# Media attention with p normalised on POOL before its transpose, values stationary, and a new order of steps

## The chip, the cores and the metric

One NeuronCore of a Trainium2 chip runs the whole program. The metric is the device time of one execution in microseconds (us); lower is better. Times of before and after are medians of several runs of the same program.

## The reference

Sixteen rows of 128 tokens and 256 features go through four layers. Layer 0 is a gated cross attention over a memory, layer 1 a decoder block (self attention, cross attention, two-expert MLP). Layers 2 and 3 are alike and are the ones that the change touches. Cut to their core:

```python
def _L2_xattn_ref(x, media, media_mask, ln_q_g, ln_q_b, Wq, Wkv, Wo, attn_gate, ...):
    HEADS = 16; DIM_HEAD = 64; INNER = HEADS * DIM_HEAD
    qn = layernorm(x, ln_q_g, ln_q_b)
    q = qn @ Wq * DIM_HEAD ** (-0.5)
    k, v = jnp.split(media @ Wkv, 2, axis=-1)
    ...
    sim = jnp.einsum('bhid,bhjd->bhij', q, k)
    sim = jnp.where(media_mask[:, None, None, :], sim, neg_inf)
    attn = jax.nn.softmax(sim, axis=-1)
    out = jnp.einsum('bhij,bhjd->bhid', attn, v)
    x = x + jnp.tanh(attn_gate) * (out.reshape(...) @ Wo)
    h = layernorm(x, ln_ff_g, ln_ff_b)
    return x + jnp.tanh(ff_gate) * (jax.nn.gelu(h @ W1, approximate=False) @ W2)
```

Per row and layer the media attention has 16 heads of 64 features, 128 queries and 128 keys.

## The kernel before

The program is seven phases, one after the other: layer 0, layer 1's attention, layer 1's MLP, and for layers 2 and 3 each an attention phase (3 and 5) and a feed-forward phase (4 and 6). A phase runs over the 16 rows in four iterations of two units (A and B) of two rows. All activations stay on the chip.

The order of the work is written out by hand. Each phase has a function that returns one list of steps (`steps_attn2`, L236, for the media phases); every engine walks the same list and executes the part of each step that is its own, strictly in that order, with semaphores between engines. `weave` (L137) puts side steps at the ends of numbered slots. `here` marks a step of this iteration, `ahead` one of the next iteration that is done early.

The steps of a media attention phase, by the names in the code:
- `norm_q`, `scale_q`: statistics on VectorE (L1182), their rstd on POOL (`to_rstd`, L1601: a sum and a power), the scaled rows on VectorE (L1215).
- `nT2`: transposes of them on TensorE, widened by ScalarE into xn and rounded into xT (L1499), the low half on VectorE (L1329). `q2`: the queries, each a product of high and low halves (12 matmuls), copied out by ScalarE.
- `k2`, `v2`: keys (copied out by VectorE, L1315) and values (copied out by ScalarE, L1547) from the context in ctxT. With each head's 64 values stands a column of ones that `zero` (POOL, L1655) writes once.
- `scores`: for a pair of groups (2 x 4 heads) two mask matmuls and sixteen records of 64-row matmuls that alternate between the halves of the array (L887). VectorE takes the negative maximum of each group (L1256), ScalarE the four exps of each (L1464) into one of four `p` buffers.
- `turn`: four TensorE transposes of p (L906), copied out by VectorE into one of two `pT` buffers (L1157 by way of L1261).
- `values`: pT is stationary, v moves (64 columns and the ones, L910); VectorE takes the reciprocal of the ones' column and multiplies (L1264) into o.
- `oT2`: four TensorE transposes of o (L1040), rounded by ScalarE into oT2; `oT2_low`: the low half on VectorE (L1335). `wo`: 48 matmuls of high and low halves (L1045); `end` adds to x (L1353).

In `attention` (L117) the scores of a pair stand in every second slot, `turn` is two slots behind and `values` three. norm_q and scale_q of the next iteration stand one to a slot. Every step with a result in PSUM takes the next of the eight banks in turn (L340); before it writes, TensorE waits until the bank's last holder was emptied (`take`, L1098, `EMPTIED`, L296). A softmax table load precedes the first exp of an iteration of the loop.

Of the kernel before, what the change touches and what calls it, by code (L numbers as in the profile page):

```python
# [30 lines left out]
P = 128  # L31
# [3 lines left out]
ROWS = 2  # L35
# [27 lines left out]
P_RING = 4  # L63
PT_RING = 2
# [52 lines left out]
def attention(streams):  # L117

    groups = [(kind, u, b, g) for kind, u in streams for b in range(ROWS) for g in range(GROUPS)]
    slots = []
    for i in range(len(groups) + SKEW_O):
        slot = []
        if i < len(groups) and groups[i][0] != "media":
            slot += here(("scores",) + groups[i])
        elif i < len(groups) and i % 2 == 0:
            slot += here(("scores",) + groups[i], ("scores",) + groups[i + 1])
# [107 lines left out]
def steps_attn2(norms, pre):  # L236
    def low(u):
        return here(*[("oT2_low", u, b, j) for b in range(ROWS) for j in range(2)])

    n = ROWS * GROUPS  # L240
    end = 2 * n + SKEW_O - 1
    a, b = (here(*[("oT2", u, b, j) for b in range(ROWS) for j in range(2)]) for u in range(UNITS))
    return weave(attention([("media", A_), ("media", B_)]),
                 (here(*pre_attn2(B_)), 0, n - 2),
                 (a, n, n + SKEW_O),
                 (low(A_), n + 1, n + SKEW_O + 1),
                 (here(("wo", A_), ("end", A_)), n + SKEW_O + 2, n + SKEW_O + 2),
                 (ahead(*norms), n, n + 3),
                 (b[0:3], end - 3, end - 1),
                 (low(B_)[0:2], end - 2, end - 1),  # L250
                 (ahead(*pre[:-3]), n + SKEW_O + 1, end - 1),
                 (ahead(*pre[-3:-2]), end, end),
                 (b[3:], end, end),
                 (ahead(*pre[-2:]), end, end),
                 (low(B_)[2:], end, end),
# [3 lines left out]
def steps_ff2(norms, pre):  # L259
# [41 lines left out]
class Phase:  # L301


    def __init__(self, index, before):
# [29 lines left out]
        self.place[("zero",)] = 0  # L334
        self.of_kind["zero"] = 0
# [4 lines left out]
        self.bank = {s: i % BANKS for i, s in enumerate(jobs)}  # L340

# [18 lines left out]
def between(ph):  # L360
# [15 lines left out]
    if ph.index in (3, 5):  # L376


        if ph.index == 3:
# [4 lines left out]
            steps[at:at] = last + [(ph, 0, ("zero",))]  # L384
# [21 lines left out]
for _k, _e in (("cv", "mm"), ("v2", "mm"), ("mem", "mm"), ("gate0", "mm"), ("out0", "fused"), ("qk", "sum"), ("nT2", "mm"), ("nT", "mm"), ("up1", "mm"), ("up1", "h")):  # L406
# [3 lines left out]
def build(nc, dram, out):  # L410
    with ExitStack() as ctx:
# [46 lines left out]
        p_ring = [sb_twin(f"p{i}", [P, BANK]) for i in range(P_RING)]  # L458
        pT_ring = [sb_twin(f"pT{i}", [P, BANK]) for i in range(PT_RING)]
# [115 lines left out]

        def head_width(kind):
            return {"self": HD1, "cross": HDC, "media": HD2}[kind]

        def v_view(kind, u):

            w = head_width(kind) + 1
# [3 lines left out]
        def head_of(kind, g, j):  # L585

            return g // 2 * 2 * QUAD + 2 * j + g % 2 if kind == "media" else g * QUAD + j
# [31 lines left out]
        def out_of(kind, u, b, g):  # L619

            w = head_width(kind)
            if kind == "media":
                pairs = o[u][:, b * INNER + g // 2 * BANK:b * INNER + (g // 2 + 1) * BANK]
                return pairs.rearrange("p (m s w) -> p m s w", m=QUAD, s=2)[:, :, g % 2, :]
# [147 lines left out]
        def _(pe):  # L772
# [133 lines left out]
            def turn_p(ph, it, s, bank):  # L906
                pe.wait_ge(*after(ph, it, ("scores",) + s[1:], "exp"))
                turn(s, ph.bank[s], [p_ring[ph.place[s] % P_RING][:, j * P:(j + 1) * P] for j in range(QUAD)])

            def values(ph, it, s, bank):  # L910
                kind, u, b, g = s[1:]
                pe.wait_ge(*after(ph, it, ("turn",) + s[1:], "copied"))
                if (b, g) == (0, 0) and kind == "media":
                    if ph.index == 3:
                        pe.wait_ge(sems["zero", "done"], 1)
                if (b, g) == (0, 0):
                    pe.wait_ge(*after(ph, it, {"self": ("v1", u), "cross": ("cv", u), "media": ("v2", u, ROWS - 1, 1)}[kind], "copied"))
                w = head_width(kind) + 1
                for j in range(QUAD):
                    t = mm(bank[:, j * w:(j + 1) * w], pT_ring[ph.place[s] % PT_RING][:, j * P:(j + 1) * P],  # L920
                           v_view(kind, u)[:, b, head_of(kind, g, j), :], True, True)
# [232 lines left out]
        def _(dve):  # L1154
# [105 lines left out]

            def turn(ph, it, s, bank):  # L1261
                copy(ph, it, s, pT_ring[ph.place[s] % PT_RING][:, :], bank[:, :])

# [89 lines left out]
            def end(ph, it, s, bank):  # L1353
# [14 lines left out]
                else:  # L1368
# [7 lines left out]
                          scale_mlp=scale, scale_q=scale, scale_ff=scale, qk=qk, scores=scores, turn=turn,  # L1376
# [43 lines left out]
        def _(act):  # L1420
# [43 lines left out]
            def scores(ph, it, s, bank):  # L1464
                i = ph.place[s]
                act.wait_ge(*after(ph, it, s, "max"))

                before, back = ph.earlier(("turn",) + s[1:], P_RING)
                act.wait_ge(*after(ph, it, before, "copied", back))
                for j in range(QUAD):  # L1470
# [290 lines left out]
```

## Time and profile before

| what | us |
|---|---|
| median of 3 runs | 1693.32 (1692.87 to 1697.88) |
| the profiled execution | 1686.46 |
| its span on the core | 1684.4 |
| busy of the span: TensorE, VectorE, ScalarE, POOL | 1552.4, 967.5, 668.8, 246.7 |

The media attention phases lie at about 800 to 1140 us and 1242 to 1570 us of the span. In the rows, PE is TensorE, PEld its weight loads, DVE VectorE, ACT ScalarE. A timeline row gives the start, the time it took, the engine, the line, the operation with its output and inputs, and how many instructions were merged into the row. Matmuls are pipelined and their ends modelled, so the distance between two starts says what a step cost. A fp32 matmul is two records, a transpose one.

### The profile page before, as it was taken

To read this page: it belongs to the slowest core of one execution; us is meant where nothing else is said; L and a number is where in the kernel's file an instruction comes from. 1 tells how busy PE (TensorE), PEld (TensorE's weight loads), DVE (VectorE), ACT (ScalarE), POOL (GpSimd) and SP (SyncE) were. 2 spreads that over 40 slices of the span, in tenths; PEclk is the share of its full clock that TensorE was granted. 3 is DMA by queue.
4 is the path that set the end of the run, shared out by engine and by line. 5 is a ranking of instruction groups with operands and counts; after the bars stand their busy time and mean duration, and the time that the engine had idled before them with its cause. 6 is when DMAs were issued, how large, how long until landed. Compare 5 with 4: busy or idle time off the path is not lost.

```text
span 1684.4 us, 31094 instructions
## 1 busy us (share of the span) xinstructions
PE 1552.4 (92%) x11106; PEld 1339.0 (79%) x11106; DVE 967.5 (57%) x2163; ACT 668.8 (40%) x1773; POOL 246.7 (15%) x346
## 2 busy tenths in 40 slices
PE   5879899899899899999889999998999999899899
PEld 4747677667667679999778878887988878788799
DVE  2646655646646675676274646564655555647554
ACT  1314334434424462222454444443336353535332
POOL 0134324324324300000000000000100000000010
PEclk9989999999999889999999999999999999999999
DMA  3203000000000020000100000002000000000000
GB/s 144 69 13 107 4 1 3 3 0 3 3 0 1 1 82 1 0 0 1 53 5 4 3 3 3 1 1 82 0 33 25 4 3 3 3 0 1 1 25 26
DMA packets 13224, 30.20 MB, mean 18 GB/s; under 512 B 2400, under 2 KB 8800, under 8 KB 12512
## 3 DMA queue, kind: packets, MB, share of 16 engines
q1 hardware_dynamic: 13152, 29.23, 4.9%
q8 instruction: 47, 0.77, 0.2%
q14 instruction: 25, 0.20, 0.0%
HBM read 27.13 MB, written 2.10 MB: 17 GB/s over the span
## 4 chain that ended last, share of the span: by engine, by line
PE 77%; DVE 10%; issue 6%; ACT 3%; POOL 2%; DMA 0%; DVEq 0%; SPq 0%; ACTq 0%; POOLq 0%
PE bank L774 69%; PE bank L787 8%; DVE nmax L1258 2%; DVE pT L1157 2%; DVE stats L1187 1%; ACT p L1472 1%; DVE xn L1233 1%; POOL kbd L1652 1%; DVE xn L1237 1%; POOL rstd L1619 1%; DVE o_rounded L1342 0%; ACT hT L1423 0%; DVE aggr L1192 0%; DVE xn L1235 0%; DMA p<-in_media 0%
## 5 line engine op out<-in xcount | busy, mean ns | idle before, releaser
L1472 ACT ACTIVATE p<-bank,nmax 128x128 f32<-128x128 f32 x1024 | 285.4, 375 | 394.3 <-DVE nmax L1258 393.9
L774 PE MATMUL bank<-v,pT 128*128 128x65 f32 (+2 forms) x2048 | 258.1, 263 | 46.1 <-issue 25.0
L774 PEld LDWEIGHTS bank<-v,pT 128*128 128x128 f32 x2048 | 252.3, 194 | 54.0 <-issue 42.3
L1258 DVE TENSOR_REDUCE nmax<-bank 128x4 f32<-128x512 f32 x256 | 170.1, 686 | 161.7 <-PE bank L774 161.4
L774 PE MATMUL bank<-w_ff_rounded,hT_rounded 128*128 128x256 f32 x944 | 218.4, 287 | 0.8 <-DVE kbd L1320 0.8
L774 PE MATMUL bank<-kbd,hT 64*128 64x128 f32 (+1 forms) x1280 | 205.1, 342 | 5.0 <-ACT hT L1423 3.9
L787 PEld LDWEIGHTS bank<-consts,p 128*128 128x128 f32 x1040 | 125.4, 143 | 100.4 <-issue 79.5
L774 PE MATMUL bank<-xT_rounded,w_ff_rounded 128*128 128x256 f32 x864 | 196.8, 286 | 4.5 <-issue 3.0
L1157 DVE COPY pT<-bank 128x512 f32<-128x512 f32 x256 | 174.6, 682 | 34.8 <-PE bank L787 34.3
L774 PE MATMUL bank<-xn_rounded,w_ff_rounded 128*128 128x256 f32 x608 | 172.9, 284 | 0.0
L787 PE MATMUL bank<-consts,p 128*128 128x128 f32 x1040 | 161.6, 278 | 7.5 <-ACT p L1432 5.0
L774 PEld LDWEIGHTS bank<-w_ff_rounded,hT_rounded 128*128 128x128 f32 x944 | 165.3, 195 | 1.2 <-DVE kbd L1320 1.2
L774 PEld LDWEIGHTS bank<-xT_rounded,w_ff_rounded 128*128 128x128 f32 x864 | 149.5, 193 | 5.5 <-issue 5.5
L1652 POOL TENSOR_TENSOR kbd<-hT,consts 128x1024 f32<-128x1024 f32 x64 | 121.1, 1913 | 82.3 <-ACT hT L1423 82.3
L774 PEld LDWEIGHTS bank<-kbd,hT 64*128 64x128 f32 (+1 forms) x1280 | 114.8, 192 | 16.9 <-issue 10.8
L1614 POOL TENSOR_TENSOR ms<-aggr,eps 128x2 f32<-128x2 f32 x32 | 8.2, 255 | 757.4 <-DVE aggr L1192 757.4
L1423 ACT ACTIVATE o<-bank 128x512 f32<-128x512 f32 x96 | 57.2, 596 | 152.4 <-PE bank L774 148.4
L774 PEld LDWEIGHTS bank<-xn_rounded,w_ff_rounded 128*128 128x128 f32 x608 | 117.6, 193 | 0.0
L1423 ACT ACTIVATE hT<-bank 128x512 f32<-128x512 f32 (+1 forms) x136 | 76.6, 564 | 86.7 <-PE bank L774 81.8
L774 PE MATMUL bank<-xT_rounded,kbd_rounded 128*128 128x256 f32 x352 | 100.5, 286 | 0.0
L774 PE MATMUL bank<-w_ff_rounded,o_rounded 128*128 128x256 f32 x352 | 99.5, 283 | 0.0
L1370 DVE SCALAR_TENSOR_TENSOR x_all<-bank,tgates,x_all 128x512 f32 (+1 forms) x32 | 24.0, 751 | 130.7 <-PE bank L774 130.7
(147 smaller groups left out, 2798.8 us busy)
## 6 DMA issues: line engine op xcount, KB each, us to landing
ctxT<-in_ctxT SPq DMA_DIRECT2D x32, 128.0 KB, 2.4
w_ff<-in_w1b SPq DMA_DIRECT2D x6, 640.0 KB, 6.6
w_att<-in_w2a SPq DMA_DIRECT2D x1, 3072.0 KB, 10.6
w_att<-in_w3a SPq DMA_DIRECT2D x1, 3072.0 KB, 10.3
w_att<-in_w1a SPq DMA_DIRECT2D x1, 2432.0 KB, 12.3
hT<-in_xT SPq DMA_DIRECT2D x8, 256.0 KB, 3.1
o<-in_x SPq DMA_DIRECT2D x8, 256.0 KB, 3.1
w_ff<-in_w2b SPq DMA_DIRECT2D x1, 2048.0 KB, 7.4
```

The lines of the kernel that those rows point to most:

```text
L774: return pe.matmul(dst, lhsT, rhs, start=first, stop=last)
L787: t = pe.transpose(bank[:, i * P:(i + 1) * P], src, ident[:])
L1157: dve.tensor_copy(dst, src).then_inc(sems[s[0], "copied"], 1)
L1187: t = dve.bn_stats(stats[:, u, b, :], of(b))
L1233: t = dve.tensor_scalar(xn[u][:, b, e:e + 1, :], x_b, rstd[:, u, b, e:e + 1], None, ALU.mult)
L1237: t = dve.tensor_scalar(xn[u][:, b, 0:1, :], x_b, aggr[:, u, b, 0:1], rstd[:, u, b, 0:1], ALU.subtract, ALU.mult)
L1258: dve.tensor_reduce(nmax[:, ph.place[s] % P_RING, :], bank[:, :].rearrange("p (h t) -> p h t", h=QUAD), AX_X, ALU.max, negate=True).then_i ...
L1370: t = dve.scalar_tensor_tensor(out=x_u, in0=r, scalar=tgates[:, n:n + 1], in1=x_u, op0=ALU.mult, op1=ALU.add)
L1423: act.activation(dst, src, func, scale=scale).then_inc(sems[s[0], event], 1)
L1472: t = act.activation(p_ring[i % P_RING][:, part], bank[:, part], ACT.Exp, bias=nmax[:, i % P_RING, j:j + 1])
L1619: pool.tensor_tensor(r, ms[:, u, 2, :], minus_half[:, :], ALU.pow).then_inc(sems[s[0], "pow" if experts else "rstd"], 1)
L1652: pool.tensor_tensor(w.k1[:, b, half * n:(half + 1) * n, :], src.unsqueeze(1).broadcast_to([P, n, P]), rows_of.unsqueeze(2).broadcast_to([ ...
```

## The change

In the media phases only:
- the exps also write their sums (`rsum`); a new step `share` takes the reciprocals of a pair of groups on VectorE and multiplies both p buffers by them in place on POOL;
- `values` and the transposes of o are replaced by a new `oT2`: v is stationary (64 columns), pT moves, and the two heads of a pair write partitions 0 to 63 and 64 to 127, so that the output is already transposed. The column of ones and `zero` go;
- the unit of order is a pair of groups in one slot: `turn` stands three pairs behind the scores, the new `oT2` four. p has eight buffers, four of them in columns of `kbd` that the phase doesn't use;
- scores take banks 0 to 3 in turn, all other steps banks 4 to 7;
- the projections are placed anew: for B k2, then v2, then q2 over four slots; for the next A k2 in slots 4 and 5, nT2 in 6, v2 in 7, q2 in 9 to 11; norm_q and scale_q of A stand in slot 4, those of B in slot 5; wo of A in slot 8.

```diff
+MEDIA_RING = 8
...
+def pairs_of_heads(streams):
+    pairs = [("media", u, b, 2 * i) for u in streams for b in range(ROWS) for i in range(GROUPS // 2)]
+    slots = []
+    for k in range(len(pairs) + 4):
+        slot = []
+        if 0 <= k - 4 < len(pairs):
+            slot += here(("oT2",) + pairs[k - 4][1:3] + (pairs[k - 4][3] // 2,))
+        if 0 <= k - 3 < len(pairs):
+            slot += here(*[("turn",) + pairs[k - 3][:3] + (pairs[k - 3][3] + i,) for i in range(2)])
+        if 0 <= k - 4 < len(pairs):
+            slot += here(("oT2_low",) + pairs[k - 4][1:3] + (pairs[k - 4][3] // 2,))
+        if k < len(pairs):
+            slot += here(*[("scores",) + pairs[k][:3] + (pairs[k][3] + i,) for i in range(2)])
+        if 0 <= k - 1 < len(pairs):
+            slot += here(("share",) + pairs[k - 1])
+        slots.append(slot)
+    return slots
...
 def pre_attn2(u):
-    keys_and_values = [s for j in range(IC // 2) for s in (("k2", u, j), ("v2", u, j // 2, j % 2))]
-    return [("nT2", u), ("mrow", u)] + keys_and_values + [("q2", u, j) for j in range(IC // 2)]
+    keys, values, queries = ([(k, u, j) for j in range(IC // 2)] for k in ("k2", "v2", "q2"))
+    values = [("v2", u, j // 2, j % 2) for _, u, j in values]
+    return [("nT2", u), ("mrow", u)] + keys + values + queries
...
+    n = ROWS * GROUPS // 2
+    end = 2 * n + 3
+    return weave(pairs_of_heads([A_, B_]),
+                 (here(*pre_attn2(B_)), 0, n - 1),
+                 (ahead(*norms[0:2]), n, n),
+                 (ahead(*norms[2:]), n + 1, n + 1),
+                 (ahead(*pre[2:6]), n, n + 1),
+                 (ahead(*pre[0:2]), n + 2, n + 2),
+                 (ahead(*pre[6:10]), n + 3, n + 3),
+                 (here(("wo", A_), ("end", A_)), n + 4, n + 4),
+                 (ahead(*pre[10:]), end - 2, end),
                  (here(("wo", B_), ("end", B_)), end, end))
...
+        if index in (3, 5):
+
+            of_scores = [s for s in jobs if s[0] == "scores"]
+            others = [s for s in jobs if s[0] != "scores"]
+            self.bank = {s: i % QUAD for i, s in enumerate(of_scores)} | {s: QUAD + i % QUAD for i, s in enumerate(others)}
...
             def oT2(ph, it, s, bank):
                 u, b, j = s[1:]
-                pe.wait_ge(*after(ph, it, ("values", "media", u, b, 2 * j + 1), "normed"))
-                turn(s, ph.bank[s], [o[u][:, b * INNER + m * P:b * INNER + (m + 1) * P] for m in range(4 * j, 4 * j + 4)])
+                pe.wait_ge(*after(ph, it, ("turn", "media", u, b, 2 * j + 1), "copied"))
+                pe.wait_ge(*after(ph, it, ("v2", u, b, j), "copied"))
+                for i in range(QUAD):
+                    for side in range(2):
+                        to = bank[side * HD2:(side + 1) * HD2, i * P:(i + 1) * P]
+                        t = mm(to, v_view("media", u)[:, b, j * 8 + 2 * i + side, :], pT_ring[side][:, i * P:(i + 1) * P], True, True)
+                t.then_inc(sems[s[0], "mm"], 1)
...
+            def share(ph, it, s, bank):
+
+                u, b, g = s[2:]
+                i = ph.place[("scores",) + s[1:]] % P_RING
+                dve.wait_ge(*after(ph, it, ("scores", "media", u, b, g + 1), "exp"))
+                dve.reciprocal(rshare[:, i:i + 2, :], rsum[:, i:i + 2, :]).then_inc(sems[s[0], "rinv"], 1)
...
+                    if s[1] == "media":
+                        t = act.activation(p[:, part], bank[:, part], ACT.Exp, bias=nmax[:, i, j:j + 1],
+                                           accum_out=rsum[:, i, j:j + 1])
...
+            def share(ph, it, s, bank):
+
+                i = ph.place[("scores",) + s[1:]] % P_RING
+                pool.wait_ge(*after(ph, it, s, "rinv"))
+                for n in range(2):
+                    p = p_of(ph, s[:4] + (s[4] + n,)).rearrange("q (h t) -> q h t", h=QUAD)
+                    t = pool.tensor_tensor(p, p, rshare[:, i + n, :].unsqueeze(2).broadcast_to([P, QUAD, P]), ALU.mult)
                 t.then_inc(sems[s[0], "done"], 1)
```

## Rows read from the trace of the kernel before

**Rows 1.** Busy time and instructions of each engine in one media iteration
```profile
1429.00:1508.00 79.00, 74.38 (x621) 65.85 (x622) 45.03 (x97) 35.46 (x95) 2.51 (x6) 1.00 0.01 2
```

**Rows 2.** TensorE timeline: first mask matmul of two iterations and of their followers
```profile
914.18 0.39 PE L774 MATMUL bank<-kbd,share 64*128 64x512 bf16 x2
...
994.54 0.39 PE L774 MATMUL bank<-kbd,share 64*128 64x512 bf16 x2
...
1428.99 0.39 PE L774 MATMUL bank<-kbd,share 64*128 64x512 bf16 x2
...
1507.71 0.39 PE L774 MATMUL bank<-kbd,share 64*128 64x512 bf16 x2
```

**Rows 3.** TensorE timeline: wo; scores, nT2, k2, v2, next scores; turn, values, oT2
```profile
908.33 0.28 PE L774 MATMUL bank<-w_att_rounded,hT_rounded 128*128 128x256 f32 x1
...
1429.21 1.05 PE L774 MATMUL bank<-kbd,hT 64*128 64x128 f32 x16
1430.20 0.66 PE L787 MATMUL bank<-consts,xn 128*128 128x128 f32 x4
1430.69 1.03 PE L774 MATMUL bank<-ctxT,w_att 128*128 128x256 f32 x4
1431.56 1.02 PE L774 MATMUL bank<-w_att,ctxT 128*128 128x512 f32 x2
1432.51 0.39 PE L774 MATMUL bank<-kbd,share 64*128 64x512 bf16 x2
...
1460.60 0.60 PE L787 MATMUL bank<-consts,p 128*128 128x128 f32 x4
1461.04 1.00 PE L774 MATMUL bank<-v,pT 128*128 128x65 f32 x8
1461.88 0.61 PE L787 MATMUL bank<-consts,o 128*128 128x128 f32 x4
```

**Rows 4.** VectorE timeline: nT2's low half, two maxima; TensorE: the first values
```profile
921.37 0.69 DVE L1333 TENSOR_TENSOR xn_rounded<-xn,xT_rounded 128x512 fp32r<-128x512 f32 x1 [4.59 <-ACT xT_rounded L1509]
...
922.58 1.28 DVE L1258 TENSOR_REDUCE nmax<-bank 128x4 f32<-128x512 f32 x2
...
924.55 1.08 PE L774 MATMUL bank<-v,pT 128*128 128x65 f32 x8 [2.82 <-issue]
```

**Rows 5.** ScalarE timeline: eight exps, nT2 widened, nT2 rounded, a v2 copy
```profile
917.59 2.17 ACT L1472 ACTIVATE p<-bank,nmax 128x128 f32<-128x128 f32 x8
919.60 1.07 ACT L1505 ACTIVATE xn<-bank,consts 128x256 f32<-128x256 f32 x2
920.70 0.63 ACT L1509 ACTIVATE xT_rounded<-xn 128x512 fp32r<-128x512 f32 x1
921.24 0.58 ACT L1423 ACTIVATE v<-bank 128x512 f32<-128x512 f32 x1
```

**Rows 6.** ScalarE timeline: two exps with an accumulator, in phase 0
```profile
21.57 0.37 ACT L1432 ACTIVATE p<-bank,nmax 128x128 f32<-128x128 f32 x1 [3.21 <-DVE nmax L1165]
...
21.93 0.36 ACT L1432 ACTIVATE p<-bank,nmax 128x128 f32<-128x128 f32 x1
```

**Rows 7.** POOL: 128x512 products (min/median/max in ns), then one rstd in the timeline
```profile
L1634 POOL TENSOR_TENSOR xn<-o,vm_here x16: 1038/1039/1042, 146.5 to 555.8; 128x512 f32<-128x512 f32 x16
...
L1628 POOL TENSOR_TENSOR o<-hT x8: 1261/1262/1267, 112.5 to 498.9; 128x512 f32<-128x512 f32 x8
...
949.36 0.19 POOL L1614 TENSOR_TENSOR ms<-aggr,eps 128x2 f32<-128x2 f32 x1 [59.11 <-DVE aggr L1192]
949.63 0.69 POOL L1619 TENSOR_TENSOR rstd<-ms,minus_half 128x2 f32<-128x2 f32 x1
```

**Rows 8.** VectorE timeline: the statistics of norm_q, and scale_q after other steps
```profile
948.12 0.75 DVE L1187 BATCH_NORM_STATS2 stats<-x_all 128x6 f32 x2
...
950.91 0.73 DVE L1237 TENSOR_SCALAR xn<-x_all,aggr,rstd 128x256 f32 x2
```

**Rows 9.** Busy time and granted clock behind the wait of 2.82 us
```profile
927.50:929.00 1.50, 1.50 (x8) 0.56 (x8) 0.00 (x0) 0.53 (x1) 0.00 (x0) 0.50 0.00 0
```
The columns of a row of a stretch are its bounds, its length, busy us and instructions of PE, PEld, DVE, ACT and POOL, the granted clock as a share of full speed, DMA share and GB/s.

More of the change, by code:

```diff
@@ L124, in attention @@
         slot = []
-        if i < len(groups) and groups[i][0] != "media":
+        if i < len(groups):
             slot += here(("scores",) + groups[i])
-        elif i < len(groups) and i % 2 == 0:
-            slot += here(("scores",) + groups[i], ("scores",) + groups[i + 1])
         if 0 <= i - SKEW_T < len(groups):
@@ L383, in between @@
             at = steps.index((ph, 0, ("v2", A_, 0, 0)))
[L384 removed]
+            steps[at:at] = last
         at = steps.index((ph, 0, ("q2", A_, 0)))
@@ L405 @@
     del PRIME[_k, "mm"]
-for _k, _e in (("cv", "mm"), ("v2", "mm"), ("mem", "mm"), ("gate0", "mm"), ("out0", "fused"), ("qk", "sum"), ("nT2", "mm"), ("nT", "mm"), ("up1", "mm"), ("up1", "h")):
+for _k, _e in (("cv", "mm"), ("v2", "mm"), ("mem", "mm"), ("gate0", "mm"), ("out0", "fused"), ("qk", "sum"), ("nT2", "mm"), ("nT", "mm"), ("up1", "mm"), ("up1", "h"), ("oT2", "mm")):
     PRIME[_k, _e] = max(ph.of_kind.get(_k, 0) for ph in PHASES)
@@ L574, in x_low, with p_of @@
             return xn[u][:, c, 1, :]
+        p_media = [p[:, :] for p in p_ring] + [kbd[u][:, at:at + BANK] for at in (2304, 2816) for u in range(UNITS)]
+        def p_of(ph, s):
+            i = ph.place[("scores",) + s[1:]]
+            return p_media[i % MEDIA_RING] if s[1] == "media" else p_ring[i % P_RING][:, :]
         def head_width(kind):
@@ L906, in turn_p @@
             def turn_p(ph, it, s, bank):
-                pe.wait_ge(*after(ph, it, ("scores",) + s[1:], "exp"))
-                turn(s, ph.bank[s], [p_ring[ph.place[s] % P_RING][:, j * P:(j + 1) * P] for j in range(QUAD)])
+                if s[1] == "media":
+                    pe.wait_ge(*after(ph, it, ("share",) + s[1:4] + (s[4] // 2 * 2,), "done"))
+                else:
+                    pe.wait_ge(*after(ph, it, ("scores",) + s[1:], "exp"))
+                turn(s, ph.bank[s], [p_of(ph, s)[:, j * P:(j + 1) * P] for j in range(QUAD)])
             def values(ph, it, s, bank):
@@ L912, in values @@
                 pe.wait_ge(*after(ph, it, ("turn",) + s[1:], "copied"))
-                if (b, g) == (0, 0) and kind == "media":
-                    if ph.index == 3:
-                        pe.wait_ge(sems["zero", "done"], 1)
                 if (b, g) == (0, 0):
-                    pe.wait_ge(*after(ph, it, {"self": ("v1", u), "cross": ("cv", u), "media": ("v2", u, ROWS - 1, 1)}[kind], "copied"))
+                    pe.wait_ge(*after(ph, it, {"self": ("v1", u), "cross": ("cv", u)}[kind], "copied"))
                 w = head_width(kind) + 1
@@ L1259, in scores @@
                                        AX_X, ALU.max, negate=True).then_inc(sems[s[0], "max"], 1)
+            def share(ph, it, s, bank):
[3 more added lines that the diff above has]
+                dve.reciprocal(rshare[:, i:i + 2, :], rsum[:, i:i + 2, :]).then_inc(sems[s[0], "rinv"], 1)
             def turn(ph, it, s, bank):
+                if s[1] == "media":
+                    u, b, g = s[2:]
+                    before, back = ph.earlier(("oT2", u, b, g // 2), 1)
+                    dve.wait_ge(*after(ph, it, before, "mm", back))
                 copy(ph, it, s, pT_ring[ph.place[s] % PT_RING][:, :], bank[:, :])
@@ L1549, in v2 @@
                 if ph.index == 3:
-                    act.wait_ge(sems["zero", "done"], 1)
-                copy(ph, it, s, v_view("media", u)[:, b, j * 8:(j + 1) * 8, 0:HD2],
+                    act.wait_ge(*after(PHASES[2], ITERS - 1, ("down", B_), "mm"))
+                copy(ph, it, s, v_view("media", u)[:, b, j * 8:(j + 1) * 8, :],
                      bank[:, :].rearrange("p (h d) -> p h d", d=HD2))
@@ L1653, in spread_keys @@
                                         rows_of.unsqueeze(2).broadcast_to([P, n, P]), ALU.mult).then_inc(sems[s[0], "done"], 1)
-            def zero(ph, it, s, bank):
-                pool.wait_ge(*after(PHASES[2], ITERS - 1, ("down", B_), "mm"))
-                for u in range(UNITS):
-                    t = pool.memset(v_view("media", u)[:, :, :, HD2], 1.0)
+            def share(ph, it, s, bank):
[4 more added lines that the diff above has]
+                    t = pool.tensor_tensor(p, p, rshare[:, i + n, :].unsqueeze(2).broadcast_to([P, QUAD, P]), ALU.mult)
                 t.then_inc(sems[s[0], "done"], 1)
```

44 lines of the change are left out of this document (12 added, 32 removed), and 2 rows, old and new, of the table EVENTS.

## The prediction

> **What bounds the kernel now.** I read the mean of each engine over one media iteration first, because the change touches only the two media attention stages. In an iteration of 79 us TensorE is busy for 74.4, VectorE for 45.0, ScalarE for 35.5, POOL for 2.5 [rows 1]. Next I took the start of an iteration as its first mask matmul and measured start to start: 78.72 us at full clock, 80.36 us in an iteration with one fall of the clock [rows 2]. There are four iterations in each of the two stages, so eight, and a microsecond per iteration is 8 us of the kernel.
>
> Then the TensorE timeline, for prices. The profile's matmul durations overlap, so I use the distance from one start to the next [rows 2, 3]: a pair of score groups (2 mask and 16 further records) 1.21, plus 0.09 when it follows a 128-row step; four transposes 0.44; the values of one group 0.84; k2 0.87 and v2 0.86; wo 5.76 for 48 matmuls, so 0.12 each, and q2 with 12 of them 1.43. An iteration of before is then 8x1.30 scores + 16x0.44 turns + 16x0.84 values + 8x0.44 oT2 + 8x0.87 + 8x0.86 + 8x1.43 + 2x5.76 + 2x0.45 (nT2) = 72.1 us. The other 6.6 of 78.7 are waits. The longest shows what kind they are: the first values wait 2.82 us [rows 4] because VectorE sits on the low half of nT2, which sits on ScalarE's rounding, which sits behind eight exps, and VectorE's queue is in order. TensorE is the bound, with one such in-order wait.
>
> **What the change takes from TensorE.** Values become the stationary operand, so the output comes out transposed and the 8x0.44 = 3.5 us of oT2's transposes go. A pair's 16 values records (2x0.84 = 1.68) become 16 records with 64 stationary and 128 moving columns, on alternate column halves. No row of before shows a column half. Bounds: the scores' 16 records on alternate row halves take 0.99, so 0.062 each [rows 3]; a full-width fp32 transpose of 128 columns takes 0.11, which would make 16x0.11 = 1.76. I take 0.99, the nearest form, and 0.2 for the two changes of shape, so 1.2 a pair; the range keeps 1.0 to 1.95. TensorE's work becomes 72.1 - 3.5 - 13.4 + 8x1.2 = 64.8.
>
> The Trainium skill, TensorEngine Tiling (Array Packing), Performance Considerations, says that a stationary side of at most 64 columns allows two column tiles, up to twice the speed; its Key Properties say that a change of tiling mode drains the engine, which speaks against the step. The trace agrees on the drain (0.09) and has nothing on columns; the first rule alone would give about 0.85 a pair, half of today's 1.68, and 62 us of work.
>
> **What it adds elsewhere.** *ScalarE*: each media exp gets an accumulator. Phase 0 has this form: with the read of the accumulator, exp to exp is 0.36 [rows 6], against 2.01 / 8 = 0.25 now [rows 5]. A pair takes 2.88 instead of 2.01; +7.0 an iteration, on an engine with 35.5 busy of 79. *POOL*: two products of 128x512 a pair. Nearest rows: 1.04 with both inputs broadcast and 1.26 with neither [rows 7]; p is full and 1/sum broadcast, so 1.1; 2.2 a pair. *VectorE* loses sixteen reciprocals and sixteen products that read a bank and gains eight short reciprocals: less work on an engine that isn't the bound. The p-buffers lie in unused kbd columns and the removed memset is paid once: nothing. The context loads that wait for v2 are not late: v2 of A moves to slot 7, its next reader, k2 of A, runs half an iteration later. Entering the stage, down and end of B come three k2 (2.6 us) later, and SP's next load with them, far from its reader.
>
> **Where the waits go.** Scores get banks 0 to 3, all 52 other jobs of an iteration share banks 4 to 7, so each needs the job four back emptied (before: eight back, scores included). norm and scale now stand in one slot, behind POOL's share. I walk the queues in their written order, at full clock, from the first mask matmul at 0. VectorE's steps cost 0.6 from start to start [rows 4], ScalarE's copies 0.54 [rows 5].
>
> Slots 0 to 3. exp 0 starts at 3.41 as now (917.59 - 914.18) and ends at 6.29. nT2 of B takes 1.10 and 0.63 [rows 5], to 8.05. VectorE does its low half, then two k2 copies, and comes to max 1 at 9.86, though scores 1 were done at 4.7. exp 1 starts at 10.67, exp 2 (behind a v2 copy) at 14.08, ends at 16.96; the copy of the second v2 ends at 17.56. Turn 0 needs that bank: 17.66. Until there TensorE had 12.7 us of work: **4.9 lost**.
>
> Slots 4 and 5. Turn 0, scores 3, three q2, the first new oT2 and turn 1 bring VectorE to turn 1's copy at 26.3. Two copies, a low half, two maxima, the reciprocal: 29.5. Stats and aggregate 1.24 [rows 7, 8]. POOL began its share of 2.2 at the reciprocal and takes up the rstd only then, 0.96 more [rows 7]: 32.7. scale 0.65 [rows 8], copy of k2: 34.1. Turn 2's second half needs that bank: TensorE stands from 31.4 to 34.2, **2.8 lost**. Slot 5 repeats it for B: 34.6 to 42.4, **3.0 lost**. Behind the waiting scale stand the k2 copies, the next turn copies, a low half and the maxima; for them wait TensorE (banks) and ScalarE (exps). Before, POOL was free when its rstd was asked for, and VectorE came to the scale after other steps [rows 8].
>
> Slots 6 and 7. Turn 3's copies, low half, max 6 at 44.7; exp 6 to 48.4, nT2 of A to 50.1 and its low half hold VectorE, with turn 4's copies and max 7 behind it, until 52.55; exp 7 from 53.4 to 56.3, v2's copy, 56.9; the fifth oT2 needs its bank. TensorE has 9.0 us of work between 42.5 and 57.0: **5.5 lost**.
>
> Slots 8 to 11 are TensorE's own: 24.8 of work and 0.9 of waits for low halves, to 82.8.
>
> So 64.8 of work and some 18 of waits: **82.8 us, +4.1** against 78.72. Bounds: POOL at 1.04 or 1.26 moves it by -0.2 or +0.6; the new oT2 at 1.95 adds 0.75 at five of its eight places, +3.8; at 1.0 it takes 1.0 off.
>
> **The clock.** After the 2.82 of idle time the granted clock fell to 0.50, the 1.2 GHz level [rows 9]; that iteration took 1.64 longer [rows 2]. The iteration from 1429 kept its full clock throughout [rows 1]. The new order has four idle stretches of 2 to 3 us, two of them followed by TensorE's own work. Between -1.6 (no fall at all any more) and +3.3 an iteration; I take 0.5, nearer to nothing because the present one is in the times already and two of the four are followed by further waiting.
>
> **Sum.** 8 x (4.1 + 0.5) = +37 us. Span 1684.4, run 1686.46, so the profiled execution would be 1723. The measured median, 1693.32, lies 6.9 above that run; I add the difference to it: **1730**.
>
> **Rivals.** *TensorE stays the bound.* If the waits cost the 6.6 us of now, an iteration is 71.4, -7.3, 1693 - 58 = 1635. For it: TensorE's work does fall by 7.3, and turn runs three pairs behind, so POOL's product is never waited for by turn itself. Against it: the copies that free four shared banks stand behind the low half of nT2 and behind scale in VectorE's queue, and the rows show such a wait at work. It decides at 14 us of waits an iteration: below that the change is faster. Chance 0.18. *The column halves run one after the other*: 8x3.8 on top, 1760; for it, no row has a column half; chance 0.20. *The clock falls at two more places each iteration*: 3.3 - 0.5, 8x2.8, 1752; chance 0.08. *It only trades* work for waits, both near 7 us: 1693, chance 0.06.
>
> **How the numbers follow.** Forecast as summed: 0.48. Slower by over 0.3% (0.3% is about what a measurement of this kernel can tell from no change): 0.48 + 0.20 + 0.08 = 0.76; within 0.3%: 0.06; faster: 0.18. The upper end adds the serial halves and a part of the clock's price to the sum: 1768. The lower end takes the cheap oT2, the cheap POOL and waits that are 5 us shorter than walked: 8 x (4.6 - 1.2 - 5) is -13, so 1680; the rest of the faster case is left out.
>
> **What the new profile would show.** Right: TensorE busy less per iteration, idle stretches before the turn transposes of slots 3, 5 and 6 put down to VectorE's k2 copies or ScalarE's v2 copies; VectorE idle before scale, released by POOL's rstd; exps 0.36 apart; 16 oT2 records within 1.0 to 1.2 us. Wrong: an iteration under 78; oT2 records 0.11 apart (then the price of the halves); POOL products far from 1.1; VectorE reaching max 1 before 9 us.

## The result, and the profile after

The changed kernel takes 1715.87 us (median of four runs, 1711.58 to 1717.26) against 1693.12 (four runs, 1692.87 to 1697.88): 1.0123 times as long, with a 95% interval of 1.0098 to 1.0149. The forecast was 1730, the range 1680 to 1768. The profiled execution of after, 1716.19 us (span 1714.4), lies at its median; that of before, 1686.46, lay 6.9 below its own, and below each of 29 further runs of before that were taken beside the experiments (1688.26 to 1699.70). The mean granted clock was 0.968 in that execution and 0.961 to 0.966 in the 29.

The first view is again the busy time per media iteration, start to start. The columns are those of [rows 1]: stretch, length, then busy us and instructions of PE, PEld, DVE, ACT and POOL, the granted clock, DMA.

```profile
1368.53:1452.63 84.10, 73.44 (x586) 58.77 (x587) 36.75 (x72) 40.23 (x159) 18.66 (x22) 0.92 0.01 3
1452.63:1534.76 82.13, 70.43 (x586) 56.75 (x586) 36.55 (x72) 40.12 (x159) 18.66 (x22) 0.96 0.00 2
```

Against [rows 1], TensorE has fewer instructions and is idle for some 11 us of the iteration in place of 4.6; VectorE fell from 45.0 to 36.6, ScalarE rose from 35.5 to 40.1, POOL from 2.5 to 18.7. TensorE, the fullest engine, is further from full than before, ScalarE and POOL are busier but far from it, and the iteration is longer: the time is in waits. The six media periods that lie whole between two starts are 84.80, 82.12, 83.76, 83.03, 84.10 and 82.13, mean 83.32. The same six of before are 78.72, 80.36, 81.93, 78.74, 80.38 and 78.72, mean 79.81 ([rows 2] show two).

The second view is TensorE's timeline in the iteration that starts at 1452.63. The columns are start, length, engine, line, tiles and count; the bracket is the idle time ahead of the step and what ended it.

```profile
1459.90 1.13 PE L793 MATMUL bank<-ctxT,w_att 128*128 128x256 f32 x4 [1.41 <-ACT xn L1545]
1461.89 1.13 PE L793 MATMUL bank<-w_att,ctxT 128*128 128x512 f32 x2 [0.86 <-DVE kbd L1355]
...
1469.93 1.09 PE L806 MATMUL bank<-consts,p 128*128 128x128 f32 x8 [1.49 <-ACT v L1458]
...
1486.33 0.66 PE L806 MATMUL bank<-consts,kbd 128*128 128x128 f32 x4 [2.67 <-DVE kbd L1355]
...
1494.90 0.66 PE L806 MATMUL bank<-consts,kbd 128*128 128x128 f32 x4 [1.44 <-DVE kbd L1355]
...
1501.81 1.12 PE L793 MATMUL bank<-w_att,ctxT 128*128 128x512 f32 x2 [1.07 <-ACT xn L1545]
1504.99 4.30 PE L793 MATMUL bank<-w_att,ctxT 128*128 128x512 f32 x6 [2.06 <-DVE o_rounded L1377]
1509.23 1.09 PE L793 MATMUL bank<-pT,v 128*64 128x128 f32 x16
```

Seven waits, each for a copy that empties a bank or feeds the next step, each of 0.9 to 2.7 us and 11.0 together; two more of 0.18 and 0.37 come later. The iteration of before that starts at 1428.99 has three, of 2.82, 0.70 and 1.00. The six records at 1504.99 took 4.24 us to the next step, 0.71 each, where [rows 3] give 0.43 to 0.48 for this form: the clock. The granted clock of the two stretches where it was not 1.00:

```profile
1486.30:1495.00 8.70, 7.19 (x51) 5.60 (x52) 6.11 (x15) 3.50 (x17) 2.88 (x4) 0.80 0.00 0
1503.00:1510.00 7.00, 5.00 (x20) 2.46 (x22) 3.25 (x7) 4.35 (x20) 2.04 (x2) 0.76 0.00 0
```

Each goes with one of the two longest waits, 2.67 and 2.06 us, as [rows 9] lay behind 2.82.

The third view is the timeline of POOL and VectorE around the first layer norm of the same iteration.

```profile
1481.85 2.04 POOL L1701 TENSOR_TENSOR kbd<-kbd,rshare 128x512 f32<-128x512 f32 x2 [5.95 <-DVE rshare L1290]
1483.85 0.19 POOL L1654 TENSOR_TENSOR ms<-aggr,eps 128x2 f32<-128x2 f32 x1
1484.12 0.69 POOL L1659 TENSOR_TENSOR rstd<-ms,minus_half 128x2 f32<-128x2 f32 x1
...
1482.54 0.25 DVE L1216 BATCH_NORM_AGGREGATE aggr<-stats 128x2 f32<-128x6 f32 x2 [0.15 <-DVE stats L1211]
1484.93 0.74 DVE L1261 TENSOR_SCALAR xn<-x_all,aggr,rstd 128x256 f32 x2 [2.15 <-POOL rstd L1659]
1485.58 1.28 DVE L1355 COPY kbd<-bank 128x512 f32<-128x512 f32 x2
```

VectorE has the aggregate at 1482.8, but POOL is in its two products until 1483.9 and only then begins the rstd. VectorE stands for 2.15 us with the two key copies queued behind it; for the first of them the turn at 1486.33 waits, 2.67 us. In [rows 7] POOL had been idle when the same rstd was asked for, and in [rows 8] VectorE had other steps between.

### The profile page after: what moved, and what is told of

It reads as the page before. It is cut to its first block, busy times and chain, and to the rows that moved or that the text cites. A ratio compares the mean times of both kernels' runs of the same rounds, so it can differ in the third digit from the quotient of the medians.

```text
span 1714.4 us, 31178 instructions
## 1 busy us (share of the span) xinstructions
PE 1525.9 (89%) x10850; PEld 1275.5 (74%) x10850; DVE 903.1 (53%) x1971; ACT 707.7 (41%) x2285; POOL 378.0 (22%) x472
## 4 chain that ended last, share of the span: by engine, by line
PE 53%; issue 27%; POOL 8%; DVE 7%; ACT 4%; DMA 0%; SPq 0%; POOLq 0%; DVEq 0%; ACTq 0%
PE bank L793 47%; PE bank L806 6%; POOL p L1701 3%; POOL kbd L1701 2%; DVE pT L1181 1%; POOL rstd L1659 1%; DVE nmax L1282 1%; ACT kbd L1510 1%; DVE xn L1257 1%; POOL kbd L1692 1%; DVE stats L1211 1%; ACT p L1510 1%; DVE o_rounded L1377 1%; DVE xn L1259 0%; POOL ms L1654 0%
## 5 line engine op out<-in xcount | busy, mean ns | idle before, releaser
L1513 ACT ACTIVATE p<-bank,nmax 128x128 f32<-128x128 f32 x512 | 146.0, 368 | 259.2 <-DVE nmax L1282 258.9
L793 PE MATMUL bank<-kbd,hT 64*128 64x128 f32 (+1 forms) x1280 | 217.0, 367 | 5.0 <-ACT hT L1458 3.9
L806 PEld LDWEIGHTS bank<-consts,p 128*128 128x128 f32 x784 | 96.1, 145 | 90.7 <-issue 77.2
L1701 POOL TENSOR_TENSOR p<-p,rshare 128x512 f32<-128x512 f32 x64 | 66.7, 1064 | 362.8 <-DVE rshare L1290 362.8
L793 PEld LDWEIGHTS bank<-kbd,hT 64*128 64x128 f32 (+1 forms) x1280 | 126.2, 215 | 17.2 <-issue 10.8
L793 PEld LDWEIGHTS bank<-v,pT 128*128 128x128 f32 x1024 | 127.0, 195 | 12.9 <-DVE pT L1181 10.2
L793 PE MATMUL bank<-v,pT 128*128 128x9 f32 (+1 forms) x1024 | 126.5, 254 | 10.6 <-DVE pT L1181 10.3
L806 PE MATMUL bank<-consts,p 128*128 128x128 f32 x784 | 118.1, 280 | 16.9 <-ACT v L1458 11.7
L1510 ACT ACTIVATE p<-bank,nmax 128x128 f32<-128x128 f32 x256 | 89.9, 376 | 93.6 <-DVE nmax L1282 93.6
L1510 ACT ACTIVATE kbd<-bank,nmax 128x128 f32<-128x128 f32 x256 | 90.2, 389 | 74.2 <-DVE nmax L1282 74.1
L1701 POOL TENSOR_TENSOR kbd<-kbd,rshare 128x512 f32<-128x512 f32 x64 | 66.5, 1060 | 170.0 <-DVE rshare L1290 170.0
```

Of the source, the lines that this page charges most:

```text
L793: return pe.matmul(dst, lhsT, rhs, start=first, stop=last)
L806: t = pe.transpose(bank[:, i * P:(i + 1) * P], src, ident[:])
L1510: t = act.activation(p[:, part], bank[:, part], ACT.Exp, bias=nmax[:, i, j:j + 1], accum_out=rsum[:, i, j:j + 1])
L1513: t = act.activation(p[:, part], bank[:, part], ACT.Exp, bias=nmax[:, i, j:j + 1])
L1701: t = pool.tensor_tensor(p, p, rshare[:, i + n, :].unsqueeze(2).broadcast_to([P, QUAD, P]), ALU.mult)
```

## Experiments

All ran with the timing of before beside them. Periods are means of the six whole media iterations in the profiled execution; the changed kernel's is 83.32 us, before's 79.81.

**The layer norms taken apart.**

```diff
-                 (ahead(*norms[0:2]), n, n),
-                 (ahead(*norms[2:]), n + 1, n + 1),
+                 (ahead(*norms[0:1]), n - 1, n - 1),
+                 (ahead(*norms[1:2]), n, n),
+                 (ahead(*norms[3:]), n + 1, n + 1),
                  (ahead(*pre[2:6]), n, n + 1),
+                 (ahead(*norms[2:3]), n, n),
```

> The changed kernel with norm_q of A at the end of slot 3 and scale_q of A in slot 4, norm_q of B at the end of slot 4 and scale_q of B in slot 5; nothing else. Theory (VectorE's in-order wait for POOL's rstd behind POOL's share holds the turn copies): the two idle stretches ahead of the second half of turns 2 and 3 (2.7 and 1.4 us, and the cold clock with them) shrink to under 0.5 us each, VectorE's wait for rstd (2.15 us twice) goes, an iteration falls from 82 to 84 us to about 76 to 78, the kernel to 1665 to 1685 us. Rival (TensorE or the narrow oT2 is what binds, waits only move): within 8 us of 1716. Rival (banks shared by four bind, not VectorE): the two stretches stay above 1.5 us each, 1700 to 1716.

1678.03 us, 0.9902 of before (0.9863 to 0.9941), period 78.14. Each norm now has a slot of scores between it and its scale. VectorE's timeline in the two slots:

```profile
1453.43 1.41 DVE L1263 TENSOR_SCALAR xn<-x_all,aggr,rstd 128x256 f32 x2
...
1456.84 0.25 DVE L1218 BATCH_NORM_AGGREGATE aggr<-stats 128x2 f32<-128x6 f32 x2 [0.15 <-DVE stats L1213]
1457.05 1.29 DVE L1183 COPY pT<-bank 128x512 f32<-128x512 f32 x2
...
1460.16 1.41 DVE L1263 TENSOR_SCALAR xn<-x_all,aggr,rstd 128x256 f32 x2
```

No idle time stands ahead of either scale. Placing four steps differently, with nothing else changed, gives back more than the whole loss. The time is saved where it should be: from the first mask matmul of slot 3 to that of slot 7 the mean is 24.0 us in place of 29.5.

**All steps take the eight banks in turn.**

```diff
-        if index in (3, 5):
-
-            of_scores = [s for s in jobs if s[0] == "scores"]
-            others = [s for s in jobs if s[0] != "scores"]
-            self.bank = {s: i % QUAD for i, s in enumerate(of_scores)} | {s: QUAD + i % QUAD for i, s in enumerate(others)}
```

> The changed kernel with its steps taking all eight banks in turn, scores included, as before the change. Theory (banks are only where the wait shows in slots 4 and 5, VectorE's queue is its cause; in slots 3 and 8 the bank itself binds): scores 3 start about 1.7 us earlier, wo of A about 3 us earlier, slots 4 to 6 keep 0 to 1 us of their loss; an iteration of about 78 us, 1675 to 1695 us. Rival (four shared banks are the whole cause): 18 us of waits fall to the 7 of before, 72 us an iteration, under 1640. Rival (own banks for scores help): slower than 1716.

1674.27 us, 0.9871 of before (0.9841 to 0.9902), period 77.52. That is a little faster than the 1675 to 1695 that I had expected. VectorE still stands at rstd, but TensorE's waits moved, as the timeline of the two engines shows:

```profile
1451.81 0.73 DVE L1256 TENSOR_SCALAR xn<-x_all,aggr,rstd 128x256 f32 x2 [2.15 <-POOL rstd L1654]
...
1455.04 1.09 PE L788 MATMUL bank<-pT,v 128*64 128x128 f32 x16 [0.71 <-issue]
...
1458.15 0.39 PE L788 MATMUL bank<-kbd,share 64*128 64x512 bf16 x2 [1.00 <-ACT p L1505]
...
1463.24 1.09 PE L788 MATMUL bank<-pT,v 128*64 128x128 f32 x16 [3.21 <-issue]
```

Behind the first rstd wait TensorE now loses 0.71 us where it lost 2.67, because the second half of a turn no longer needs the bank of a key projection that VectorE has yet to copy; but it loses 1.00 ahead of the next scores, and behind the second rstd wait 3.21 where it lost 1.44. My expectation that slots 4 to 6 would keep only 0 to 1 us of their loss was wrong: from the first mask matmul of slot 3 to that of slot 7 the mean is 28.5 us against 29.5. The larger part of the 5.8 us lies elsewhere: slot 3 starts 1.35 us sooner, and the stretch behind the last scores, where the changed kernel waits 1.07 and 2.06 us ahead of the next values, takes 31.7 us in place of 35.1. So the four shared banks cost 5.8 us an iteration, but little of it where VectorE stands for rstd.

**No sums in the exps.** The accumulators are left out, so the sums are a constant 1 and the weights aren't normalised.

```diff
-                        t = act.activation(p[:, part], bank[:, part], ACT.Exp, bias=nmax[:, i, j:j + 1],
-                                           accum_out=rsum[:, i, j:j + 1])
+                        t = act.activation(p[:, part], bank[:, part], ACT.Exp, bias=nmax[:, i, j:j + 1])
...
+                    pool.memset(rsum[:, :, :], 1.0).then_inc(zeroed, 1)
```

> The changed kernel without the accumulators of the media exps; the sums are left out, POOL multiplies by a constant 1. Theory (three sets of exps lie on the path in slots 0 to 3 and two in slots 6 and 7): 0.87 us less at each of the five, 4.3 an iteration, 1675 to 1690 us. Rival (ScalarE is off the path, 41% busy): within 5 us of 1716.

1686.43 us, 0.9942 of before (0.9919 to 0.9965), period 79.52. ScalarE's timeline of the changed kernel, the first and the last of the eight exps of a pair (between each two stands the read of an accumulator), and the step behind them:

```profile
1505.65 0.37 ACT L1510 ACTIVATE kbd<-bank,nmax 128x128 f32<-128x128 f32 x1 [2.75 <-DVE nmax L1282]
...
1508.06 0.39 ACT L1510 ACTIVATE kbd<-bank,nmax 128x128 f32<-128x128 f32 x1
1508.41 2.09 ACT L1458 ACTIVATE v<-bank 128x512 f32<-128x512 f32 x4
```

ScalarE's timeline without the sums, the same steps:

```profile
1398.70 2.17 ACT L1510 ACTIVATE kbd<-bank,nmax 128x128 f32<-128x128 f32 x8 [2.75 <-DVE nmax L1282]
1400.71 2.34 ACT L1458 ACTIVATE v<-bank 128x512 f32<-128x512 f32 x4
```

From the first exp to the copy 2.76 us against 2.01 per pair: 0.75, or 6.0 an iteration, of which 3.8 came off the period. ScalarE is busy for less than half of the iteration, but the value copies behind its exps are what the turn at 1469.93 waits for.

**The column halves one after the other.**

```diff
-                for i in range(QUAD):
-                    for side in range(2):
+                for side in range(2):
+                    for i in range(QUAD):
```

> The changed kernel with the four matmuls of one column half first and then the four of the other, the same work in another order. Theory (neighbours on different column halves run side by side, 0.062 us a record): the 16 records take about 1.7 us in place of 1.03, at five places on the path, +3 to +4 us an iteration, 1738 to 1750 us. Rival (a record with 64 stationary columns is cheap by itself): no change, 1711 to 1720.

1731.18 us (two runs, 1728.08 and 1734.29), 1.0212 of before (1.0167 to 1.0257), period 85.42. TensorE's timeline of the changed kernel, the 16 records of one pair and the step that follows:

```profile
1476.79 1.09 PE L793 MATMUL bank<-pT,v 128*64 128x128 f32 x16
1477.82 1.09 PE L806 MATMUL bank<-consts,p 128*128 128x128 f32 x8
```

TensorE's timeline with the halves one after the other, the same steps:

```profile
1491.32 1.58 PE L793 MATMUL bank<-pT,v 128*64 128x128 f32 x16
1492.83 1.09 PE L806 MATMUL bank<-consts,p 128*128 128x128 f32 x8
```

1.03 against 1.51 us for the same 16 records, 3.8 an iteration; 2.1 of it reached the period, less than the 3 to 4 that I had expected. Part lies in front of waits that end when they did: in the iteration from 1467.18 TensorE waits 2.18 us ahead of the turn of slot 4 where it waited 2.67, and 0.54 ahead of the next values where it waited 1.07. The granted clock is also a little higher, 0.96 in the mean of the six iterations against 0.94; the two shares aren't separated.

**Norms apart and eight banks in turn, together.**

> The two edits that each gave the change's gain back, together: the layer norms split over four places, and all steps taking the eight banks in turn. Alone the first took the mean media iteration from 83.3 to 78.1 us, the second to 77.5. Theory A, they remove different waits (the first rstd behind POOL's products on VectorE, the second TensorE's wait for a bank that ACT or VectorE has not emptied): the savings of 5.2 and 5.8 us add, iteration 72 to 74, median 1625 to 1645. Theory B, they remove the same wait from its two ends (a full ring lets TensorE run on while VectorE stands at rstd): iteration 76 to 77.5, median 1655 to 1675. The trace of the ring alone still shows VectorE 2.15 us before xn behind rstd twice, but TensorE waits of 0.71 and 3.21 us right behind them, so part of it must add: I expect 75, median 1650.

1641.97 us, 0.9688 of before (0.9643 to 0.9734), period 73.74. The savings alone were 5.2 and 5.8 us, together 9.6: nearly a sum (which would be 72.3), so the two are mostly different waits: alone, the norms save all of theirs between slots 3 and 7, the banks 4.8 of their 5.8 us outside them. The longest waits that were left in TensorE's timeline of one iteration, each below the low half on VectorE's timeline, and behind them the busy times of that iteration, with columns as above:

```profile
1399.63 0.69 DVE L1365 TENSOR_TENSOR xn_rounded<-xn,xT_rounded 128x512 fp32r<-128x512 f32 x1 [5.32 <-ACT xT_rounded L1546]
...
1401.33 0.39 PE L790 MATMUL bank<-kbd,share 64*128 64x512 bf16 x2 [2.03 <-DVE kbd L1352]
...
1435.79 0.69 DVE L1365 TENSOR_TENSOR xn_rounded<-xn,xT_rounded 128x512 fp32r<-128x512 f32 x1 [3.92 <-ACT xT_rounded L1546]
...
1438.34 1.12 PE L790 MATMUL bank<-w_att,ctxT 128*128 128x512 f32 x2 [2.06 <-DVE o_rounded L1374]
```

```profile
1391.70:1464.77 73.07, 66.75 (x585) 54.79 (x585) 37.83 (x72) 40.08 (x159) 18.94 (x22) 1.00 0.01 2
```

Both waits are for a step of VectorE that stands behind the low half of a turn of normalised text.

**POOL's product almost removed.** One head of the eight of a pair is multiplied; seven eighths of the normalisation are left out.

```diff
-                for n in range(2):
-                    p = p_of(ph, s[:4] + (s[4] + n,)).rearrange("q (h t) -> q h t", h=QUAD)
-                    t = pool.tensor_tensor(p, p, rshare[:, i + n, :].unsqueeze(2).broadcast_to([P, QUAD, P]), ALU.mult)
+                for n in range(1):
+                    p = p_of(ph, s[:4] + (s[4] + n,)).rearrange("q (h t) -> q h t", h=QUAD)[:, 0:1, :]
+                    t = pool.tensor_tensor(p, p, rshare[:, i + n, 0:1].unsqueeze(2).broadcast_to([P, 1, P]), ALU.mult)
```

> The changed kernel with POOL multiplying one head of eight per pair (128x128 once in place of 128x512 twice), so seven eighths of the normalisation are left out; waits, order and the reciprocal stay. POOL's step falls from 2.04 to about 0.3 us. Theory A, POOL's product matters only as what stands ahead of the two layer-norm steps in POOL's queue: VectorE's 2.15 us before xn falls to about 1.2 twice an iteration, and since TensorE's waits behind it (2.67 and 1.44 us) fall with it, iteration 81 to 82 from 83.3, median 1700 to 1708. Rival B, the turns of every pair wait for POOL: six to eight slots would gain up to 1.7 us each, iteration 73 to 78, median 1640 to 1675. Rival C, POOL's share is off the path altogether: 1712 to 1718.

1697.86 us, 1.0029 of before (1.0010 to 1.0047), period 80.32. The timeline at the first layer norm of an iteration, VectorE's wait and TensorE's behind it:

```profile
1468.88 0.74 DVE L1261 TENSOR_SCALAR xn<-x_all,aggr,rstd 128x256 f32 x2 [1.17 <-POOL rstd L1659]
...
1470.27 0.66 PE L806 MATMUL bank<-consts,kbd 128*128 128x128 f32 x4 [1.69 <-DVE kbd L1355]
```

2.15 became 1.17 us, 2.67 became 1.69: one for one. POOL's step takes 0.40 in place of 2.04, 13 us less an iteration, and the period falls by 3.0, a little more than the theory of the queue had and not the 5 to 10 of the rival in which every turn waits for POOL. What remains of the rstd wait is the rstd itself, so in the changed kernel the product costs by its place in POOL's queue.

**Turns two pairs behind.** In the order of the slots, `k - 4` becomes `k - 3` and `k - 3` becomes `k - 2`, with one slot fewer (`end = 2 * n + 2`).

> The changed kernel with the turns two pairs behind the scores in place of three, the products with the values three behind, so the iteration's order has one slot fewer. Theory A, the third pair of distance is what covers POOL's product: turns would stand behind it by 0.5 us or more at six slots, iteration +3, median about 1740. Theory B, the distance is slack, because in the changed kernel POOL's product of a pair ends some 1 us before the place where the turn would then stand (1483.9 against about 1484.9 in the iteration from 1452.6): the slots cost the same and the tail after the last scores loses at most its idle time, iteration -2 to +1, median 1700 to 1722. I expect B.

1737.02 us, 1.0251 of before (1.0208 to 1.0293), period 85.12. My expectation fell, and the waits of TensorE in the timeline of one iteration say why:

```profile
1480.84 1.68 PE L806 MATMUL bank<-consts,p 128*128 128x128 f32 x8 [2.89 <-POOL p L1701]
...
1504.03 0.63 PE L806 MATMUL bank<-consts,kbd 128*128 128x128 f32 x4 [0.96 <-POOL kbd L1701]
...
1512.22 0.63 PE L806 MATMUL bank<-consts,p 128*128 128x128 f32 x4 [0.97 <-POOL p L1701]
...
1521.14 1.07 PE L806 MATMUL bank<-consts,p 128*128 128x128 f32 x8 [1.48 <-POOL p L1701]
```

Four turns an iteration wait for POOL, 6.3 us together; the tail behind the last scores is 4.9 shorter (30.4 against 35.3), so the mean period is only 1.8 longer. I had read the distance in a slot of the changed kernel where the turn came late through another wait. The third pair is what hides POOL's 2.04 us.

**The turns of the normalised text moved, on top of both.**

```diff
-                 (here(*pre_attn2(B_)), 0, n - 1),
+                 (here(*(pre_attn2(B_)[1:6] + pre_attn2(B_)[0:1] + pre_attn2(B_)[6:])), 0, n - 1),
...
-                 (ahead(*pre[0:2]), n + 2, n + 2),
+                 (ahead(*pre[1:2]), n + 2, n + 2),
...
+                 (ahead(*pre[0:1]), n + 4, n + 4),
                  (here(("wo", A_), ("end", A_)), n + 4, n + 4),
```

> The two edits together (norms split, eight banks in turn), and the two turns of the normalised text moved: the one of stream B from ahead of its key projections to behind them (end of slot 1), the one of the next A from slot 6 to slot 8 ahead of the output projection. What they aim at: VectorE's low-half step of such a turn waits 5.32 and 3.92 us for ScalarE's copies, with a key copy or an o_rounded behind it for which TensorE then waits 2.03 and 2.06 us an iteration. Theory A, these two waits are on the path: iteration 70 to 72 from 73.8, median 1610 to 1628. Rival B, the low-half steps only delay other things in their new places (the third maximum in slot 2, the query projections of A at the end): iteration 73 to 75, median 1634 to 1652.

1609.97 us, 0.9484 of before (0.9453 to 0.9514), just below the ranges of theory A (1610 to 1628 us, 70 to 72 an iteration): all six periods are 68.95 to 68.97. The busy times of one of them:

```profile
1371.79:1440.75 68.96, 65.74 (x585) 55.07 (x584) 38.39 (x72) 40.02 (x159) 19.36 (x22) 1.00 0.01 2
```

All waits of TensorE in the timeline of the same iteration:

```profile
1387.20 0.39 PE L791 MATMUL bank<-kbd,share 64*128 64x512 bf16 x2 [1.40 <-ACT kbd L1508]
...
1406.00 0.39 PE L791 MATMUL bank<-kbd,share 64*128 64x512 bf16 x2 [0.59 <-ACT p L1508]
...
1408.47 1.09 PE L791 MATMUL bank<-pT,v 128*64 128x128 f32 x16 [1.18 <-issue]
```

They come to 3.2 us, and the clock stays at 1.00. This version is faster than both kernels.

**One of these moves alone**, that of the next A, on the changed kernel.

> One of these two moves alone on the changed kernel: the turn of the next A's normalised text from slot 6 to slot 8, ahead of the output projection. In the changed kernel TensorE stands 1.07 us for ScalarE's copy of it and then 2.06 us for an o_rounded that VectorE does behind its low half. Theory A, both waits were on the path: iteration -2 to -3 from 83.3, median 1692 to 1702. Rival B, the output projection's work of VectorE ends no earlier, since the maxima and copies of slots 6 and 7 set it: -0.5 to +0.5, median 1712 to 1720.

1710.69 us (1702.33 to 1720.01), 1.0105 of before (1.0069 to 1.0142). That interval overlaps the changed kernel's (1.0098 to 1.0149), so a gain isn't shown. The period of 81.98, 1.3 less, comes from a profiled execution that was the fastest of the four; the medians are 5.2 us apart, 0.65 an iteration. The rows say why it is so little: the waits of 1.07 for xn and 2.06 for o_rounded ahead of the next values are gone or at most 0.75 us, but TensorE then waits 1.25 us for a value copy ahead of the fifth product with the values and up to 1.18 for an o_rounded ahead of the output projection.

## Why the prediction came out as it did

**The walk of the queues was right in its stations, and its total partly by luck.** It gave 82.8 us at full clock, and 83.3 with the clock's term; the mean measured is 83.32. Its stations, from the first mask matmul: turn 0 at 17.66, measured 17.30; VectorE at the first scale 32.7, measured 32.3; turn 2's second half 34.2, measured 33.7; turn 3's 42.5, measured 42.27; the fifth product with the values 57.0, measured 56.6; the end 82.8, measured 82.13. The named releasers are those forecast: ScalarE's value copies, VectorE's key copies, POOL's rstd, the low halves of nT2. Two things in the total offset each other. The two iterations at 82.12 and 82.13 are 0.7 shorter than the walk; the other four are longer by 0.9 to 2.7, at a mean granted clock of 0.92 to 0.94 against 0.96. And the walk's waits come to 17.1 us (4.9, 2.8, 3.0, 5.5 and 0.9), the nine of the trace to 11.6: where TensorE ran longer at the lower clock, it waited less for the same copies, and a bracket counts only from the modelled end of the record ahead (about 0.15 us). In slots 6 and 7 TensorE stood ahead of the next values, for xn and an o_rounded, and not only ahead of the fifth product as walked.

**Its small terms.** The exps with a sum stand 0.34 apart, not 0.36. POOL's two products took 2.04, not 2.2. With these too long the walk is late by 0.2 to 0.7 us at its stations. The 16 new records hold to the 1.2 that I had set, though made up otherwise, as TensorE's timeline and its records one by one show:

```profile
1476.46 0.28 PE L793 MATMUL bank<-xn_rounded,w_att_rounded 128*128 128x256 f32 x1
1476.58 0.28 PE L793 MATMUL bank<-xT_rounded,hT_rounded 128*128 128x256 f32 x1
1476.79 1.09 PE L793 MATMUL bank<-pT,v 128*64 128x128 f32 x16
```

The first starts 0.21 us behind the last record of q2, where those lie 0.12 apart, so the change of shape costs 0.09 ahead of the step. From there to the next step it is 1.03, of which the records themselves, two of them every 0.109 us, take 0.87 and the changes of shape the rest; the first transpose behind them takes 0.05 longer than the others. Together that is 1.17, and TensorE's work 64.6 us in place of 64.8.

**The column halves** run side by side where they alternate: 1.03 against 1.51 us shows that the rival of 1760 named a real mechanism, which depends on the order of two loops; its price of 3.8 us an iteration was 2.1 in the run. The Trainium skill, TensorEngine Tiling (Array Packing), Performance Considerations, gives a stationary side of at most 64 columns a factor of 2; record by record the trace agrees, with two starts every 0.109 us in one order and one at the beginning and end of the step in the other. That the two orders differ by a factor of only 1.47 comes from the changes of shape, which both pay, and from the middle of the step, where about eight records of the two halves still overlap. Its Key Properties say that a change of mode drains the engine; the trace agrees, with some 0.3 us for the two changes, where I had set 0.2.

**The step that was mis-sized is the difference against before.** The sum was 8 x 4.6, the walk against a period of 78.72. That is the period of an iteration whose clock never falls, and three of the six shown are longer; the mean is 79.81. So the increase is 83.3 - 79.8 = 3.5, and 8 x 3.5 is 28. Profile to profile the kernel grew by 29.7. The second part is the offset: I added the 6.9 us by which the profiled execution of before lies under its median, as if it belonged to the kernel; the profiled execution of after has none. The record ties the offset to the clock, which was higher in that execution (0.968) than in any of the 29 further runs of before (0.961 to 0.966), but which phases it was lower in isn't known for those. The offset comes to 7.2 with the 0.3 by which the median of after lies under its profiled run, and the base to 8 x 1.09 = 8.7; the two, less the 1.6 by which the kernel grew more than eight times that mean (29.7 - 28.1), are the 14 us between 1730 and 1716.

**The clock.** Its 0.5 was put on the walk, but the falls of before were left out of the base. In the iteration shown, both falls were nearly free. Behind the wait of 2.67 TensorE then waited 1.44 instead of the 3.0 walked. Behind that of 2.06 the six records took longer, but the fifth product needs a bank that ScalarE's first value copy empties, and that copy begins only at 1508.41, behind eight exps. In the iteration from 1285.50 the same records ran at full clock, and TensorE's timeline shows the product waiting instead:

```profile
1338.90 2.84 PE L793 MATMUL bank<-w_att,ctxT 128*128 128x512 f32 x6 [1.61 <-DVE o_rounded L1377]
1342.99 1.09 PE L793 MATMUL bank<-pT,v 128*64 128x128 f32 x16 [1.25 <-ACT v L1458]
```

From the start of the copies (1342.31 there) to the product it is 0.68 us at full clock and 0.82 behind the fall.

**The rival in which TensorE stays the bound** named the right condition, under 14 us of waits an iteration. Here 82.1 - 64.6 = 17.5 us lie beside the work, of them 11.6 in named waits; with the placement of the best experiment 69.0 - 64.6 = 4.4. The change's saving on TensorE is real, then, and its placement spends it. That the norms sit behind POOL's product, that 52 steps share four banks, and that two low halves stand ahead of copies were each shown by taking them away; how the 14.4 us between 83.32 and 68.96 divide among the three isn't settled, since a part's worth depends on the others: alone 5.2, 5.8 and, for one move, between nothing and 1.3; the first two together 9.6, both moves on top of them 4.8.

## What to carry to other kernels

When work moves from the bounding engine to others, the gain is decided by what is queued behind each new wait: walk the queues in their written order, and look for small steps (here an rstd of 0.9 us) that come to stand behind a long one. Splitting the ring of banks in two cost 5.8 us here, and not mainly at the stall that caught the eye: compare stretch by stretch before naming the place. Subtract forecasts from the mean period of the trace, not from its cleanest iteration, and from a median rather than from the one execution that was profiled.

## What had not been expected of the hardware

Two sets of eight matmuls (16 records) that differ only in whether neighbours write alternate column halves took 1.03 and 1.51 us.

The length of a wait doesn't settle whether the granted clock falls behind it: in the changed kernel it fell behind waits of 2.67 and 2.06 us, while the iteration with waits of 2.03 and 2.06 us shown with the two edits together kept 1.00 from end to end. In the iteration from 1317.30 of that same execution, with waits of 2.03 and 2.06 us at the same two steps (ended at 1326.92 and 1364.37), it fell behind both:

```profile
1328.00:1331.00 3.00, 3.00 (x8) 1.18 (x6) 2.96 (x7) 3.00 (x17) 2.04 (x2) 0.50 0.00 0
1365.60:1368.60 3.00, 3.00 (x22) 2.67 (x22) 0.08 (x2) 3.00 (x16) 2.04 (x2) 0.50 0.16 44
```

What tells the two apart was not tried.
